# Early-fusion block on one core: summing order of the last patch chunk, a shorter norm, a GELU in two parts, and idle products

## The diff under test

In the last chunk the far samples are summed before the last tap instead of after it, and the last tap's product is made by three VectorE instructions, one per image channel, each signalled by itself. In the norm the product of mean and gamma is formed while GpSimd makes the reciprocal root, and scale and shift then follow without a wait between them. The GELU of the second half first covers batch items 0 to 7 (three instructions); the other 24 items follow in three more instructions between the copies of the first token groups, and the fifth group and the weight loads wait for them. TensorE runs 12 products of the identity with itself ahead of the wait for the patches, and two more after each of the first four groups of transposes.

```diff
--- before.py
+++ after.py
@@ -57,6 +57,7 @@
 DEEP, PAIRS = 2, 4
 LAST_CUT, EARLY = 4, 14
 HB = B // 2
+SOON = 8
 PE_TURN = {"back_to_tokens": -2.75, "normed_transpose": 1.00, "project_queries": 1.90, "project_values": 2.10, "scores": 2.75, "attend": 3.30,
            "mixture_transpose": 4.70, "logits": 5.05, "slots_transpose": 5.90, "weights_transpose": 6.65, "dispatch": 6.95}
 ACT_TURN = {"take_patches": -1.70, "take_normed": 1.40, "take_queries": 2.30, "squares": 4.55, "take_mixture": 5.10, "exps_of_tokens": 6.20,
@@ -117,7 +118,7 @@
         slotT = carve(DC, 2, SLOTS)
         half_neg, gelu_warm = carve(128, 2), carve(1, 1)
         bn6, bn2 = carve(DC, 2, HT, 6), carve(DC, 2, 2)
-        bn_r, bn_s, bn_t = carve(DC, 2), carve(DC, 2), carve(DC, 2)
+        bn_r, bn_s, bn_t, bn_m = carve(DC, 2), carve(DC, 2), carve(DC, 2), carve(DC, 2)
         off_all = carve(128, HT)
         st6 = carve(TOK, 4, 2, 6)
         mv1, mv2 = carve(TOK, 4, 2, 2), carve(TOK, 16, 2, 2)
@@ -246,6 +247,7 @@
         pair_ps = [bank(n)[:, 0:D] for n in (2, 3, 4, 5)]
 
         fin_ps = [[bank(n)[0:TOK, 0:D] for n in pair] for pair in ((6, 0), (7, 1))]
+        ramp_ps = bank(6)[:, 0:128]
         warm_ps = bank(3)[:, 0:128]
 
         def sem(name):
@@ -431,7 +433,7 @@
                 sp.dma_start(down_w[r][:, :, 0:LAST_CUT], parts[:, :, 0:LAST_CUT]).then_inc(ld_ring[r], 16)
                 sp.dma_start(down_w[r][:, :, LAST_CUT:FT], parts[:, :, LAST_CUT:FT]).then_inc(ld_rest, 16)
 
-            sp.wait_ge(patches, 1)
+            sp.wait_ge(patches, 2)
             sp.dma_start(bias1, fc1_b).then_inc(ld_bias, 16)
             sp.dma_start(bias2, fc2_b).then_inc(ld_bias, 16)
             for n in range(CHUNKS):
@@ -450,6 +452,10 @@
 
         @block.tensor
         def _(pe):
+            def keep_going(n, dst):
+                for _ in range(n):
+                    nc.tensor.matmul(dst, ident, ident, start=True, stop=True)
+
             def offsets(ck, wt, dst):
 
                 pe.wait_ge(ld_cols[ck % 2], 16)
@@ -457,12 +463,14 @@
                     last = nc.tensor.matmul(dst, xc[:, ck % 2, k, wt, :], woff[:, k, :], start=(k == 0), stop=(k == KC - 1))
                 last.then_inc(off_done, 1)
 
-            def transposed_sum(piece, ck=0, first=False, final=False):
+            def transposed_sum(piece, ck=0, first=False, final=False, each=None):
 
 
                 for n in range(KC * HT):
                     k, wt = n // HT, n % HT
                     c, half = k // 2, k % 2
+                    if each is not None and n % (2 * HT) == 0:
+                        pe.wait_ge(prod_v_done, each + c)
                     if first and ck and n in SAMP_CUT:
 
                         pe.wait_ge(samp_done, PIECES * (ck - 1) + SAMP_CUT.index(n) + 1)
@@ -471,6 +479,11 @@
                     if final and n + 1 in SAMP_CUT and n + 1 < KC * HT:
                         last.then_inc(acc_ready, 1)
                 return last
+
+            def far_sum_of(ck, final):
+                pe.wait_ge(outl_in[ck], 16)
+                pe.wait_ge(off_checked, ck + 1)
+                transposed_sum(lambda c, wt, q: outl[:, wt, q, c], final=final).then_inc(outl_used, 1)
 
             def convolve(ck):
 
@@ -514,17 +527,19 @@
             for ck in range(HT):
                 for t in range(TAPS):
                     n = TAPS * ck + t
+                    last_tap = n == TAPS * HT - 1
+                    if last_tap:
+                        far_sum_of(ck, False)
                     pe.wait_ge(prod_v_done, n + 1)
-                    transposed_sum(lambda c, wt, q: prod_v[:, n % PRODS, c, wt, q], ck, t == 0).then_inc(prod_v_used, 1)
+                    transposed_sum(lambda c, wt, q: prod_v[:, n % PRODS, c, wt, q], ck, t == 0, last_tap, n + 1 if last_tap else None).then_inc(prod_v_used, 1)
                     if ck and t == 3:
                         convolve(ck - 1)
                     if ck == 0 and t in OFF_AT:
                         wt = OFF_AT.index(t)
                         pe.wait_ge(off_taken, 2 * HT + wt)
                         offsets(2, wt, off_ps)
-                pe.wait_ge(outl_in[ck], 16)
-                pe.wait_ge(off_checked, ck + 1)
-                transposed_sum(lambda c, wt, q: outl[:, wt, q, c], final=True).then_inc(outl_used, 1)
+                if ck < HT - 1:
+                    far_sum_of(ck, True)
             convolve(HT - 1)
 
 
@@ -533,16 +548,21 @@
                 last = nc.tensor.transpose(slot_ps[:, SLOTS * j:SLOTS * j + SLOTS], slotn[:, DC * j:DC * j + DC], ident[0:SLOTS, 0:SLOTS])
             last.then_inc(slot_td, 1)
             pe.wait_ge(slot_td2, 1)
+            keep_going(12, ramp_ps)
             pe.wait_ge(patches, 1)
             pe.wait_ge(consts_made, 2)
 
             def back_to_tokens(g):
                 if g:
                     pe.wait_ge(s["h_patches"], g)
+                if 2 * g == SOON:
+                    pe.wait_ge(patches, 2)
                 for b in range(2):
                     for j in range(2):
                         last = nc.tensor.transpose(tok_ps[:, b, DC * j:DC * j + DC], patch_tok[:, j, :, 2 * g + b], ident[0:DC, 0:DC])
                 last.then_inc(s["tokT_done"], 1)
+                if g < 4:
+                    keep_going(2, ramp_ps)
 
             def normed_transpose(g):
                 pe.wait_ge(s["xl_done"], g + 1)
@@ -717,10 +737,6 @@
 
             pe.wait_ge(ld_bias, 32)
             pe.wait_ge(y_cleared, 1)
-            def keep_going(n):
-                for _ in range(n):
-                    nc.tensor.matmul(warm_ps, ident, ident, start=True, stop=True)
-
             for q in range(MG):
                 if q:
                     turn(q - 1)
@@ -733,9 +749,9 @@
                     down(q - 1)
             down(MG - 1)
             turn_back(MG - 2)
-            keep_going(1)
+            keep_going(1, warm_ps)
             turn_back(MG - 1)
-            keep_going(4)
+            keep_going(4, warm_ps)
             pe.wait_ge(yT_taken, MG)
 
             def gather_pair(p):
@@ -812,6 +828,11 @@
                     then(nc.vector.tensor_tensor(tap_w, haty[:, ck % 2, i], hatx[:, ck % 2, j], ALU.mult))
                     if n >= PRODS:
                         ve.wait_ge(prod_v_used, n - PRODS + 1)
+                    if n == TAPS * HT - 1:
+                        for c in range(C):
+                            weight = tap_w.rearrange("p w (r q) -> p w r q", q=PATCH)
+                            nc.vector.tensor_tensor(pixels(prod_v[:, n % PRODS])[:, c], window(ck, i, j)[:, c], weight, ALU.mult).then_inc(prod_v_done, 1)
+                        continue
                     nc.vector.tensor_tensor(pixels(prod_v[:, n % PRODS]), window(ck, i, j), bcast_c(tap_w), ALU.mult).then_inc(prod_v_done, 1)
                     if ck == 0 and t == 1:
                         for wt in range(HT):
@@ -823,10 +844,12 @@
 
 
             def affine(oc):
+                ve.wait_ge(bn_var, oc + 1)
+                ve.wait_ge(ld_const, 16 * CONSTS)
+                then(nc.vector.scalar_tensor_tensor(bn_m[:, oc:oc + 1], bn2[:, oc, 0:1], -1.0, gam[:, oc:oc + 1], ALU.mult, ALU.mult))
                 ve.wait_ge(bn_rstd, oc + 1)
-                then(nc.vector.tensor_tensor(bn_s[:, oc:oc + 1], bn_r[:, oc:oc + 1], gam[:, oc:oc + 1], ALU.mult))
-                then(nc.vector.tensor_tensor(bn_t[:, oc:oc + 1], bn2[:, oc, 0:1], bn_s[:, oc:oc + 1], ALU.mult))
-                nc.vector.tensor_tensor(bn_t[:, oc:oc + 1], bet[:, oc:oc + 1], bn_t[:, oc:oc + 1], ALU.subtract).then_inc(bn_affine, 1)
+                nc.vector.tensor_tensor(bn_s[:, oc:oc + 1], bn_r[:, oc:oc + 1], gam[:, oc:oc + 1], ALU.mult)
+                nc.vector.scalar_tensor_tensor(bn_t[:, oc:oc + 1], bn_m[:, oc:oc + 1], bn_r[:, oc:oc + 1], bet[:, oc:oc + 1], ALU.mult, ALU.add).then_inc(bn_affine, 1)
 
             for ck in range(HT - 1):
                 for oc in range(2):
@@ -1025,8 +1048,10 @@
                 for n, (lo, hi) in enumerate(zip(SAMP_CUT[:-1], SAMP_CUT[1:])):
                     if n < PIECES - 1:
                         ac.wait_ge(acc_ready, (PIECES - 1) * ck + n + 1)
+                    elif ck < HT - 1:
+                        ac.wait_ge(outl_used, ck + 1)
                     else:
-                        ac.wait_ge(outl_used, ck + 1)
+                        ac.wait_ge(prod_v_used, TAPS * HT)
                     nc.scalar.activation(flat_samp[:, 128 * lo:128 * hi], acc[:, 128 * lo:128 * hi], ACT.Copy).then_inc(samp_done, 1)
                 if ck == HT - 1:
                     break
@@ -1040,20 +1065,30 @@
                 if ck == HT - 2:
                     nc.scalar.activation(gelu_warm, half_neg[0:1, 0:1], ACT.Gelu)
 
-            for oc in range(2):
-                ac.wait_ge(bn_affine, oc + 1)
-                for ck in range(HT):
-                    src = last_conv[oc] if ck == HT - 1 else convs[:, oc, ck, :]
```

(29 more changed lines are left out.)

## The program it belongs to

```python
off = conv(x, offset_w, stride=16) + offset_b            # two offsets per pixel
sampled = sum over 4 corners of gather(corner) * weight  # bilinear, zero outside
y = einsum('bhwkc,ock->bohw', sampled, Wk)               # 768 -> 192 channels
mean, var = mean and variance of y over (batch, height, width)
yn = (y - mean) * rsqrt(var + 1e-5) * gamma + beta
patches = gelu(yn)                                       # [32, 36, 192]
h = concat([patches, txt], axis=1)                       # [32, 113, 192]
h = h + attention(layernorm(h)); h = h + soft_moe(layernorm(h))
...
```

## Where the time went without the edit

| | us |
|---|---|
| median of 3 runs | 469.74 |
| the profiled execution's own time | 470.76 |
| its span in the profile | 468.8 |
| TensorE busy | 410.7 (88%) |
| VectorE busy | 233.3 (50%) |
| ScalarE busy | 160.5 (34%) |
| GpSimd busy | 152.8 (33%) |
| chain that ended last: TensorE | 58% |
| chain: VectorE | 18% |
| chain: DMA | 14% |

### Its profile

The page is one execution under the profiler, slowest core; times in us unless marked ns, Lnnn a source line. Parts: engine busy times, 40 slices in busy tenths (PEclk is TensorE's granted clock), DMA queues, the critical chain, the costliest instruction groups (busy, mean ns, idle before and its releaser), DMA issues.

```text
span 468.8 us, 9315 instructions
## 1 busy us (share of the span) xinstructions
PE 410.7 (88%) x3580; PEld 293.2 (63%) x3580; DVE 233.3 (50%) x478; ACT 160.5 (34%) x477; POOL 152.8 (33%) x319
## 2 busy tenths in 40 slices
PE   6999799798699689999999998789999976766894
PEld 2546556758558269999999997344555543433463
DVE  0177999599986357776777664011212111011134
ACT  1084300327021333766767667211121211111143
POOL 0037765777771144546455343000000000000024
PEclk9999999899999969999999996589999999899899
DMA  8982023913002599502320508279999999999997
GB/s 261 355 284 68 2 88 100 327 64 104 3 2 101 165 362 424 245 1 92 103 103 1 190 3 270 93 281 424 423 421 421 420 423 422 421 423 423 367 235 225
DMA packets 28476, 107.13 MB, mean 229 GB/s; under 512 B 4711, under 2 KB 16233, under 8 KB 19275
## 3 DMA queue, kind: packets, MB, share of 16 engines
q1 hardware_dynamic: 26703, 106.36, 59.9%
q0 software_dynamic: 1728, 0.16, 0.7%
HBM read 95.03 MB, written 11.48 MB: 227 GB/s over the span
## 4 chain that ended last, share of the span: by engine, by line
PE 58%; DVE 18%; DMA 14%; issue 4%; ACT 3%; SPq 2%; POOL 0%; POOLq 0%; DVEq 0%; ACTq 0%
DMA arena<-weights 13%; DVE arena L815 11%; PE psum L680 6%; PE psum L565 6%; PE psum L575 5%; PE psum L659 4%; DVE psum L812 4%; PE psum L495 4%; PE psum L705 4%; PE psum L487 3%; PE psum L457 3%; PE psum L614 3%; PE psum L469 3%; PE psum L586 3%; PE psum L595 2%
## 5 line engine op out<-in xcount | busy, mean ns | idle before, releaser
L469 PE MATMUL psum<-arena 128*128 128x128 f32 x540 | 63.8, 278 | 14.0 <-DVE arena L815 10.5
L469 PEld LDWEIGHTS psum<-arena 128*128 128x128 f32 x540 | 61.0, 149 | 19.2 <-DVE arena L815 12.6
L815 DVE TENSOR_TENSOR arena<-arena,psum 128x2304 f32<-128x2304 f32 x27 | 68.9, 2553 | 7.1 <-PE psum L469 6.2
L1364 POOL TENSOR_TENSOR arena<-arena 113x192 f32<-113x192 f32 x15 | 8.6, 591 | 167.0 <-ACT arena L1151 166.9
L962 DVE COPY arena<-psum 128x192 f32<-128x192 f32 x16 | 5.7, 358 | 106.8 <-PE psum L705 106.8
L1139 ACT ACTIVATE arena<-psum 128x768 f32<-128x768 f32 x16 | 13.0, 811 | 116.7 <-PE psum L680 116.7
L659 PE MATMUL psum<-arena 128*32 128x384 f32 (+1 forms) x384 | 38.5, 472 | 15.9 <-issue 15.1
L680 PE MATMUL psum<-arena 128*32 128x384 f32 x512 | 51.9, 524 | 0.0
L705 PE MATMUL psum<-arena 128*32 128x192 f32 x768 | 36.5, 326 | 3.6 <-DMA arena<-weights 3.6
L680 PEld LDWEIGHTS psum<-arena 128*32 128x32 f32 x512 | 19.0, 117 | 27.4 <-issue 27.4
L705 PEld LDWEIGHTS psum<-arena 128*32 128x32 f32 x768 | 26.7, 110 | 11.2 <-issue 4.3
(11 more groups left out here) (159 smaller groups left out, 734.5 us busy)
## 6 DMA issues: line engine op xcount, KB each, us to landing
arena<-weights SPq DMA_DIRECT2D x63, 1152.0 KB, 22.6
far_d<-arena SPq DMA_DIRECT2D x3, 1152.0 KB, 8.2
arena<-far_d SPq DMA_DIRECT2D x3, 1152.0 KB, 5.2
arena<-x_halo SPq DMA_DIRECT2D x2, 1296.0 KB, 11.4
out<-arena SPq DMA_DIRECT2D x7, 336.0 KB
arena<-x_cols SPq DMA_DIRECT2D x2, 1152.0 KB, 7.3
off_d<-arena SPq DMA_DIRECT2D x3, 768.0 KB, 4.3
h_d<-arena SPq DMA_DIRECT2D x2, 1008.0 KB
```

The costliest lines, as they stand in the source:

```text
L469: last = nc.tensor.matmul(acc[:, 128 * n:128 * n + 128], piece(c, wt, slice(128 * half, 128 * half + 128)), ident, is_transpose=True, star ...
L815: nc.vector.tensor_tensor(pixels(prod_v[:, n % PRODS]), window(ck, i, j), bcast_c(tap_w), ALU.mult).then_inc(prod_v_done, 1)
```

## On the chip

The changed kernel takes 464.11 us (median of 4 runs, 463.64 to 471.19; the longest lies over 1.5% above the fastest, counts as a slow run and is left out of the ratio). The kernel before, run beside it, took 469.90 us (median of 4).

A forecast was written before the change was run, and what follows sets the result against it. The chain at about 144 to 173 us was taken to bound the gain, with TensorE busy afterwards: 469.7 less 1.4 less 3.0 gives 465.3, with some loss 465.6 us, range 464.2 to 468.2.

The forecast's parts named there:

- 1.4 us of shorter waits: Ahead of the first transposes: at most about 0.45 us from the sums, about 0.2 from the norm, 0.75 from the GELU.
- about 3 us of clock: First four turns lose about 0.3 us each and the query products 1.8 us, if TensorE's clock stays up.
- The clock at the first turns: Idle products over TensorE's 4.14 us GELU wait and later gaps keep the clock up: about 3 us, three chances in four.
- The GELU in two parts: Before the first transposes: three instructions of about 0.65 us become about 0.4 us, 0.75 us won; remainder fits ScalarE's 0.93 us idle.
- The shorter norm: Before the second half's GELU: takes about 0.2 us off the wait for the scale.
- The far samples ahead of the last tap: Last sums: far samples fill the 0.48 us idle before the last product, winning at most about 0.45 us.
- The end of the sum at 173 us: From about 173 us TensorE is busy without a break, so time won earlier arrives at the end nearly whole.
- the 4.4 us that the forecast counted up to 173 us: The 1.4 us of sums, norm and GELU plus the 3.0 us of clock, before some loss.

## Looking back

### Why the prediction was right at the first turns and too small at the end

**The change made the kernel 5.8 us faster (469.90 to 464.11 us, ratio 0.9873), and the cause is TensorE's clock.** The idle products alone, put into the kernel before, gave a ratio of 0.9895 (0.9853 to 0.9937), 4.9 us; without them the change kept 1.6 us (ratio 0.9966, 0.9935 to 0.9998). In the profiled pair the clock stayed up at the first turns, where the first groups of tokens are transposed, copied and multiplied to queries (2.9 us), and it stood at half for 13.8 us instead of 20.6 where attention ends and the mixture starts (3.0 us from the mixture's first products on). The forecast was 465.6 us from 1.4 us of shorter waits and about 3 us of clock, all of it at the first turns or ahead of them.

**The clock at the first turns: right.** The idle of 4.14 us ahead of the first transposes let the granted clock fall from 2.4 to 1.2 GHz near 163 us. With the products it stayed up; the first eight query products took 1.77 us instead of 3.33, and the second eight started 3.52 us earlier than before. With the products taken out the first eight took 3.33 us again. The idle products alone shortened the way from the end of the convolution to the second eight by 2.9 us (17.24 to 14.32 us), against the 3.0 us of the forecast.

**The GELU in two parts: right, and masked.** It shortens the way to the first transposes by 0.7 us (4.24 to 3.53 us), against an estimate of 0.75. In whole runs it could not be seen: with the GELU in one part again the kernel took 463.04 us, ratio 0.9856. It is not needed for the clock, which stayed up without it. The shorter norm gave its 0.2 us: from the second half's statistics to its GELU it took 2.39 us before (158.54 to 160.93) and 2.20 after (158.83 to 161.03).

**The far samples ahead of the last tap: the step that failed first.** The sums waited 0.48 us for the last product, and the forecast let the far samples fill that gap, 0.45 us at most. It did not look up when the far samples land. In the trace before, their load was issued here and took 5.1 us:

```profile
141.21 0.33 SPq L371 DMA_DIRECT2D arena<-far_d  x1
```

So they landed at about 146.3 us, when the last product was ready as well. Summed after the last tap they were in time; asked for 2.1 us earlier, they are late: in the changed kernel the sums wait 0.51 us for their load. In the kernel without idle products the same wait was 0.59 us. In two other executions, with 17 idle products and with the GELU in one part, the load was issued 2.0 us after the preceding sums had begun, not 3.4 us, and all 108 transposes of the last stretch ran without a gap, in 12.03 us. In the old order they spanned 12.72 us (137.83 to 150.55) and in the changed kernel 12.83 (138.00 to 150.83). So the new order wins 0.7 us when the far samples are loaded early, and loses 0.1 to 0.2 when they are not. Of the five profiled kernels with the new order three had them late.

**The end of the sum at 173 us: the step that cost the range.** The forecast took TensorE to be busy without a break from about 173 us on, so that time won earlier would arrive at the end nearly whole. TensorE was busy for 106.5 of the 107 us up to 280 us, but only for 3.2 of the 4.6 us from 281.0 to 285.6, and then its clock fell. So the forecast left out a second stretch at half clock, where attention runs dry and the mixture starts: 285.6 to 302.7 us and 306.1 to 309.5 us in the trace before, the 6, 5 and 8 of the clock row of the page before (slices 25 to 27). The fall moved with the work (3.2 us earlier, at 282.4), the rise moved further: the mixture started 3.71 us earlier, the clock rose 6.5 us earlier (296.1 instead of 302.7) and did not fall again behind the first GELU. That gave 3.0 us on top: 1.4 us up to the first GELU, 1.6 us from there to the second. What the low clock costs there is shown from the other side: the kernel before with the clock held up only at the end of attention and the start of the mixture, and its first turns at half clock as ever, took 463.69 us against 470.47 (ratio 0.9861). The Trainium skill, "TensorE: Matmul & The Clock Gate", Part 1, says that the gate's activity window is free-running and does not start anew with the kernel, so that the same kernel meets it at another phase from run to run. The runs show a spread that fits this: with 17 idle products ahead of the patches one program took from 463.62 to 468.40 us, at mean clocks between 0.964 and 0.976. That a phase is what differed no run here shows.

The two errors partly cancel, so that the result lies only 0.1 us outside the range is luck. Of the 4.4 us that the forecast counted up to 173 us, 3.5 came, mainly since the sums ended 0.3 us later where 0.45 us was to be won (0.2 of the 0.3 because this execution was that much later before them). By an estimate from these, 469.9 less 3.5, the kernel would have taken 466.4 us, inside the range; the 3.0 us more came from a place that the forecast did not have.

**What stays open.** That the better start of the mixture belongs to the change is not shown. The second GELU came about 5.8 us after the first, as in the changed kernel, in the profiled executions without the idle products, with the idle products alone, with 26 of them ahead of the patches and with the GELU in one part; with 17, and all of the change in place, it came 7.4 us after it, as in the kernel before. Of the kernel before only one execution was profiled; its other runs show mean clocks of 0.945 to 0.960, which do not say where the clock was low. Nor does time won at the mixture's start always arrive: in the profiled execution without the idle products the second GELU came 2.7 us earlier than in the kernel before, and 2.2 us of that were lost again later in the mixture. So about 3.5 us of the gain in the profiled pair is accounted for by the change, and 3.0 us by where the mixture's start fell.

### What to carry to other kernels

Where TensorE waits some microseconds for another engine, look at the granted clock behind the wait, not only at the wait: idle matmuls into a free bank cost nothing as long as they end before the wait does, and here they were worth 2.9 us at the place itself and 4.9 us in whole runs, against 1.6 for the shortened waits and the new order. When a change moves the work in time, list every later stretch at half clock, and widen the range by what each can give or take; here one program ranged over 4.8 us, nearly as much as the change won. Before moving work ahead of a wait, look up when its own input lands, for slack that was there in the old order may be what the new order spends.

### What the runs showed of the hardware that was not expected

The same wait of 2.2 us for the mixture's first GELU was followed by a fall of the clock in some executions and by none in others. It fell where the clock had been up for only about 1.2 us of dense products before the wait (from 302.7 to 303.9 us in the kernel before, from 300.0 to 301.2 in the profiled execution with 17 idle products). It stayed where it had been up for 2.3 to 2.7 us (from 296.1 to 298.8 us in the changed kernel, from 299.4 to 301.8 with 26 idle products, and alike in three others). So a late rise was paid for twice; that this time was what decided is not shown. The rise itself came between 2.8 and 5.8 us behind the mixture's first product, with the same products each time.

A second point is the size: the end of attention and the mixture's first round, 20 us at half clock before, were worth 6.5 us of 470 when the clock was held. The Trainium skill, "TensorE: Matmul & The Clock Gate", Part 1, says of the warm-up at a kernel's start that for modelling it costs under 1% of a typical kernel's span. Here the clock fell again in mid-kernel, and one such place alone measured 1.4%, so that figure does not cover it and the measurement decides.
